# Masked keys of an attention layer: made by ScalarE alone instead of by ScalarE and GpSimd

## What was changed

ScalarE makes all 32 copies of a group, tile by tile, and GpSimd's function for them and its three calls are taken out. Semaphores and values are as they were.

```diff
@@ ScalarE, masked_keys(g)
                 if g >= 1:
                     done(act, ("SC", 0, g - 1))
-                for t in range(1, NT, 2):
+                for t in range(NT):
                     act.wait_ge(k_ready, g - g % 2 + t // 2 + 1)
                     for h in range(8):
                         last = af(km[:, t, h, :], kT[:, t, place(g), :], ACT.Copy, scale=const[:, C_MASK + h:C_MASK + h + 1])
                     last.then_inc(km_ready[t], 1)
@@ GpSimd
-            def masked_keys(g):
-                mask = const[:, C_MASK:C_MASK + 8].unsqueeze(2).broadcast_to((128, 8, 128))
-                if g >= 1:
-                    done(pool, ("SC", 0, g - 1))
-                for t in range(0, NT, 2):
-                    pool.wait_ge(k_ready, g - g % 2 + t // 2 + 1)
-                    tt(km[:, t], kT[:, t, place(g), :].unsqueeze(1).broadcast_to((128, 8, 128)), mask,
-                       ALU.mult).then_inc(km_ready[t], 1)
-                    pool.wait_ge(km_ready[t], g + 1)
...
-                    masked_keys(0)
...
-                elif kind == "QK":
-                    masked_keys(g)
                 elif kind == "SC" and g % 2 == 0:
-                    masked_keys(g + 1)
```

## The computation

```python
# x: (32 samples, 32 tokens, 512); 32 heads of 16 features; ALiBi bias per head
q, k, v = split(x @ w_qkv.T + b_qkv)              # each (32, 32, 512)
q, k, v = (heads(z) for z in (q, k, v))           # (sample, head, token, 16)
s = q @ k.T / sqrt(16) + alibi[head]              # (sample, head, 32, 32)
out = softmax(s) @ v                              # then w_out, added to x
```

## Baseline

| quantity | value |
|---|---|
| median of 3 runs | 294.9 us (294.25 to 295.83) |
| profiled execution: time / span | 294.1 us / 292.3 us |
| TensorE busy | 268.4 us (92%), 2376 matmuls |
| VectorE busy | 196.5 us (67%) |
| ScalarE busy | 120.0 us (41%), 282 instructions |
| GpSimd busy | 92.6 us (32%), 97 instructions |
| from 80 to 180 us, busy: TensorE / VectorE / ScalarE / GpSimd | 98.4 / 82.8 / 58.1 / 36.4 us of 100 |
| chain of waits: share of TensorE / VectorE / ScalarE | 72% / 11% / 6% |
| ScalarE idle between the query eviction that ended at 139.15 us (step QE.4) and its next work | 6.90 us |

### Profiler output for the unedited kernel

One profiled execution on the slowest core, in us unless ns is written; L12 is line 12 of the kernel. 1 busy time (PEld: TensorE's weight loads), 2 busy tenths in 40 slices (PEclk: granted clock), 3 DMA queues, 4 the chain that ended last, 5 costly groups with the idle time before them and its releaser, 6 DMA issues.

```text
span 292.3 us, 5941 instructions
## 1 busy us (share of the span) xinstructions
PE 268.4 (92%) x2376; PEld 172.8 (59%) x2376; DVE 196.5 (67%) x351; ACT 120.0 (41%) x282; POOL 92.6 (32%) x97
## 2 busy tenths in 40 slices
PE   2399989999899999999999999899976989999995
PEld 2335269834348957589274896664433966653753
DVE  0868898427579798989378987899799313523211
ACT  4003620751093986039093283901963024013620
POOL 0860053900192353006072062900193007800000
PEclk9999999999999999999999999999999999999999
DMA  7999999999407000610086100007976771144011
GB/s 263 191 213 359 398 188 196 344 221 214 94 1 146 0 2 36 147 38 0 2 181 147 38 2 2 0 2 300 273 170 164 161 169 38 54 99 103 36 38 72
DMA packets 21835, 37.30 MB, mean 128 GB/s; under 512 B 7344, under 2 KB 7344, under 8 KB 21424
## 3 DMA queue, kind: packets, MB, share of 16 engines
q1 hardware_dynamic: 20848, 33.19, 45.9%
q10 hardware_dynamic: 960, 3.74, 3.6%
HBM read 32.72 MB, written 4.19 MB: 126 GB/s over the span
## 4 chain that ended last, share of the span: by engine, by line
PE 72%; DVE 11%; ACT 6%; issue 4%; DMA 4%; SPq 1%; DVEq 0%; ACTq 0%
PE acc L672 26%; PE acc L624 9%; PE acc L729 6%; PE acc L701 4%; PE acc L522 3%; ACT km L826 3%; PE acc L754 3%; PE acc L630 3%; DMA xim<-scratch 3%; PE acc L543 3%; DVE pblk L1253 2%; PE acc L656 2%; PE acc L661 2%; PE acc L642 2%; DMA chs<-in_chain_s 1%
## 5 line engine op out<-in xcount | busy, mean ns | idle before, releaser
L1009 POOL TENSOR_TENSOR km<-kT,const 128x1024 f32<-128x1024 f32 x16 | 33.1, 2067 | 50.9 <-ACT kT L815 26.3
L1253 DVE STREAM_TRANSPOSE pblk<-S 32x512 f32<-32x512 f32 x64 | 45.0, 703 | 1.2
L826 ACT ACTIVATE km<-kT,const 128x128 f32<-128x128 f32 x128 | 38.4, 396 | 15.9 <-PE acc L701 15.9
L672 PE MATMUL acc<-cH,wH 128*128 128x256 f32 x128 | 36.6, 286 | 0.5 <-DVE cL L1216 0.5
L672 PE MATMUL acc<-cL,wH 128*128 128x256 f32 x128 | 36.2, 283 | 0.0
L672 PE MATMUL acc<-cH,wL 128*128 128x256 f32 x128 | 36.2, 283 | 0.0
L729 PE MATMUL acc<-woT,oT 128*128 128x512 f32 x64 | 29.2, 599 | 1.9 <-ACT oT L900 1.9
L854 ACT ACTIVATE o_t<-acc,beta,d4c 128x512 f32<-128x512 f32 x16 | 11.6, 774 | 34.7 <-PE acc L630 22.1
L672 PEld LDWEIGHTS acc<-cH,wH 128*128 128x128 f32 x128 | 24.5, 192 | 1.4 <-DVE cL L1216 1.0
L672 PEld LDWEIGHTS acc<-cL,wH 128*128 128x128 f32 x128 | 24.6, 192 | 0.0
L672 PEld LDWEIGHTS acc<-cH,wL 128*128 128x128 f32 x128 | 24.5, 192 | 0.0
(11 more groups left out here) (191 smaller groups left out, 559.8 us busy)
## 6 DMA issues: line engine op xcount, KB each, us to landing
xim<-in_x SPq DMA_DIRECT2D x32, 256.0 KB, 10.2
xim<-scratch SPq DMA_DIRECT2D x32, 256.0 KB, 4.5
wqkvT<-in_w_qkvT SPq DMA_DIRECT2D x4, 768.0 KB, 15.7
xres<-in_x SPq DMA_DIRECT2D x8, 256.0 KB, 14.2
scratch<-xres SPq DMA_DIRECT2D x8, 256.0 KB, 5.4
out<-yout SPq DMA_DIRECT2D x8, 256.0 KB, 2.0
cwb<-in_chain_w SPq DMA_DIRECT2D x2, 800.0 KB, 15.0
woT<-in_w_outT SPq DMA_DIRECT2D x1, 1024.0 KB, 14.6
```

What stands on the lines that cost most here:

```text
L672: product = mm(out_, stationary[x_][:, s], moved, start=n_ == 0, stop=last and n_ == 3 * PH - 1, skip_group_check=not last)
L826: last = af(km[:, t, h, :], kT[:, t, place(g), :], ACT.Copy, scale=const[:, C_MASK + h:C_MASK + h + 1])
L1009: tt(km[:, t], kT[:, t, place(g), :].unsqueeze(1).broadcast_to((128, 8, 128)), mask, ALU.mult).then_inc(km_ready[t], 1)
L1253: last = v.transpose(pblk[q, half_, :, 32 * b:32 * b + 32], S[q, g % 2, 512 * half_:512 * half_ + 512].rearrange("p (h k) -> p h k", k=C))
```

## Timing with the edit

Slower: a run takes 8.0% more time than it did.

| | before | after |
|---|---|---|
| median | 295.15 us (4 runs, the three of the table before and one more; 294.25 to 295.83) | 319.0 us (4 runs, 315.95 to 320.33) |
| ratio to before | 1 | 1.0796, 95% interval 1.0713 to 1.0878 |
| profiled execution: time / span | 294.1 / 292.3 us | 318.96 / 317.2 us |
| mean granted clock of TensorE | 1.000 | 0.966 |
| busy: TensorE / VectorE / ScalarE / GpSimd | 268.4 / 196.5 / 120.0 / 92.6 us | 275.8 / 190.8 / 157.0 / 61.4 us |

The changed kernel is slower by 24 us. ScalarE has 37 us more work and TensorE, whose instructions are the same, 7.4 us more. The page of the changed kernel, costliest groups (line, engine, operation, busy us, mean ns of one, idle before): the first line answers to both of the earlier trace rows.

What follows compares the result with a forecast made beforehand. It took the attention stage to be bound by TensorE (busy 98.4 of 100 us) and the waits behind ScalarE's ordered copies; 4.7 + 1.5 + 2 + 4.7 + 2 + 2.5 = 17.4 us more gave 312 us, range 304 to 319.

Steps and rivals of the forecast that it cites:

- the direction: Whole kernel: slower, chance 0.94, against 0.03 for faster and 0.03 for within 0.5%.
- each of eight groups holds ScalarE 4.7 us longer: ScalarE in attention: 128 copies added to 128 that took 38.4 us, so about 4.7 us more per group.
- The costs by place: Attention, group by group: what the later copies cost where work waits behind them on ScalarE, about 17.4 us in sum.
- forecast 4.7 + 1.5: Scores of group 2: all 4.7 us of its own copies, plus 1 to 2 from group 1's copies ending later.
- group 3 (2): Behind group 3's copies: ScalarE's idle 1.64 and 1.20 us absorb part, so about 2 of 4.7 us remain.
- group 4 (nothing): Behind group 4's copies: ScalarE has 6.9 us of idle time, so they cost nothing.
- groups 5 and 6 (4.7 + 2): Group 5's copies on the chain ahead of the exponential, 4.7 us; group 6's query eviction later than its scores' start, about 2.
- group 7 (2.5): Eviction of group 5's attention output stands behind group 7's copies and the output projection waits for it, about 2.5 us.
- TensorE has nothing to fill the gap, so all 4.7 us: Group 2: the chain runs through its copies, exponential and query eviction to the scores, so the full 4.7 us is paid.
- Group 1: Its copies now end near 89.9 us where its scores stood at 87.6, adding 1 to 2 us.
- The strongest way to the other side: VectorE, freed of memory sharing with GpSimd's copies, gives back 5 us; overlapping ScalarE delays cost only 3; ends at 293 us.

Runs made afterwards that it cites:

- the first with filled gaps: The changed kernel plus 11, 11 and 9 extra unread 128x512 matmuls ahead of group 2's scores and the output projections of groups 3 and 5; 328.26 us, ratio 1.1092.

## Review

### Why the direction and the delays were right and the time was 7 us short

The forecast was 312 us in 304 to 319; measured were 319.0, at its upper end, and the highest of the four executions took 320.33. The direction and the delays came about as forecast. A further cost, TensorE's lowered clock, was not in the forecast, and that the median still lies in the range is luck.

**Main cause.** The added copies stand in ScalarE's queue ahead of evictions and exponentials that TensorE waits for. Filling TensorE's gaps with extra matmuls whose results nobody reads, so that its clock stays up, left 311.8 us of 319.0: about 17 of the 24 us are such delays (the span was 309.7 us against 292.3 before), and about 7 (7.2 by the medians, 6.4 by the ratios to the kernel before) are matmuls at 1.2 GHz behind the gaps. That it depends on the place and not on the amount of work is shown by two kernels with the same number of added copies: where only groups 0 and 4 had them they cost 0.1 us, where only groups 2 and 5 had them 13.4.

**The forecast that each of eight groups holds ScalarE 4.7 us longer: right.** 32 copies took 9.47 us in the changed kernel, 16 took 4.79 before.

**The costs by place, forecast as 17.4 us: right as a sum.** Start of TensorE's steps, us from the start of the span:

| step | before | changed | changed, gaps filled |
|---|---|---|---|
| scores, group 0 | 78.21 | 78.95 | 78.34 |
| scores, group 2 | 103.72 | 109.92 | 109.10 |
| keys and queries, groups 4 and 5 | 126.13 | 135.62 | 133.11 |
| scores, group 4 | 145.95 | 155.44 | 152.91 |
| scores, group 6 | 180.25 | 198.55 | 194.04 |
| values, group 7 | 193.27 | 217.76 | 210.28 |
| end of the span | 292.3 | 317.2 | 309.7 |

The first row is no effect of the copies: the 0.7 us of the changed kernel are there at 55 us already, ahead of its first copy. With the gaps filled the delay is 0.1 us in the first row and grows by 5.3 us up to the scores of group 2 (forecast 4.7 + 1.5), 1.6 for group 3 (2), nothing for group 4 (nothing), 6.8 for groups 5 and 6 (4.7 + 2), 3.2 for group 7 (2.5) and 0.4 after that (nothing): 17.4 in all, and 17.4 was the forecast sum. Agreement this close is luck, as the early groups were put too high by about as much as the late ones were put too low.

**The step that failed: "TensorE has nothing to fill the gap, so all 4.7 us".** For group 2, and likewise for the others, the forecast priced the gap by its length alone. It had no term for the clock behind it, which is to say that it put it at nothing. In the changed kernel the scores of group 2 took 3.68 us instead of 1.93, the projection after them 4.25 instead of 3.70, and the projections of groups 3 and 5 took 5.99 and 6.59 instead of 3.63: 1.75 + 0.55 + 2.36 + 2.96 = 7.6 us by the records, 7.2 us by the two medians. The trace of the kernel before could not show it, as its clock was 1.00 throughout; but it did show that TensorE waited 0.6 us ahead of the scores of group 2, and at most 1.4 us anywhere for ScalarE, and the forecast's own delay would make that first wait about 5.

**Group 1: forecast too high, and one of its two ways missed.** The forecast let group 1's copies be late for their own scores, by 1 to 2 us; those scores did wait, but 0.6 us, and the delay at the scores of group 2 is 5.3 us with the gaps filled, where 6.2 were forecast for the two groups. What it did not see is the second way, through the exponential of group 0 and VectorE's work behind it, which alone delays the scores of group 2 by 4.9 us (seen with the copies added in groups 1, 3, 6 and 7). Group 2's own copies hide it, as the later of two waits decides. So the forecast list of prices is near for the full change only and is not a list of what each group costs alone: three kernels that had the added copies in groups 0 and 4, in 2 and 5, and in 1, 3, 6 and 7 cost 0.1, 13.4 and 16.9 us, 30 together, where all eight groups cost 24. Nearly all of the surplus is the delay and the low clock around the scores of group 2, which two of the three pay in full.

**The strongest way to the other side (VectorE gives back 5 us once GpSimd makes no copies, and ScalarE's delays cost only 3): its mechanism exists, its size does not.** GpSimd's copies do hold up VectorE: subtractions of 1.23 us took 2.40 and 2.75 us beside them, and VectorE's busy time fell from 196.5 to 190.8 us. With GpSimd's copies taken away and nobody doing them the kernel took 294.95 us against 295.83, a ratio of 0.9975 with an interval up to 1.0005.

### What to carry to other kernels

Price work moved to a half-idle engine by what stands behind it in that engine's queue, group by group, and by the idle time ahead of the next eviction: two groups with such slack took 32 more copies for nothing. Where the move opens a gap of several us in TensorE's work, add the matmuls behind it at half clock; here that was 7 us on top of 17. And costs read off one trace do not add: taking one wait away uncovers the next one that ends a little earlier. Added copies in groups 2 and 5 alone cost 13.4 us, yet a kernel without them there, and without them in groups 0 and 4, was still 16.9 of the 24 us slower.

### What the runs showed of the hardware

- The clock did not answer to the length of the gap alone. Ahead of the scores of group 6 TensorE waited 2.37 us in three kernels: the 32 matmuls behind took 1.97 us in one of them (the changed kernel) and 3.04 and 3.60 in the others (the first with filled gaps, and the one with the copies added in groups 1, 3, 6 and 7). Which it will be was not to be read from the gap; why was not tried.
- A float32 matmul of 128x512 is one instruction and two records, which start about 430 to 440 ns apart at the full clock: 11 extra ones gave 22 records in 9.64 us. Eight records in a projection's row (L729, 3.43 us) are its four instructions.
- VectorE's delay beside GpSimd picks its operations. In the kernel before, the subtraction with two inputs in SBUF averaged 1562 ns over its eight instructions (two beside copies took 2.40 and 2.75 us, the other six 1.22 to 1.23) and 1225 in the changed kernel; the transposes, with one input, took 703 ns in both, eight of them from 104.96 us on beside copies too. The Trainium skill, "SBUF — State Buffer", section "SBUF: two separate sides", says that GpSimd and VectorE lock the shared port pair for a whole instruction, and that VectorE's operations with two SBUF inputs are among those blocked; the trace agrees, as an operation of 0.21 us took 1.51 beside a masked copy and ended at 187.20 us, just behind the copy's end at 187.14.
